# A convolution and focused-attention kernel: the batch loop of five engines written as hardware loops

## The chip, the cores and the metric

The kernel runs on one core of one Trainium2 chip. The metric is the device time of one execution in microseconds (us); lower is better. Five engines work side by side, each on its own list of instructions: TensorE (PE; its weight loads are listed apart as PEld), VectorE (DVE), ScalarE (ACT), GpSimd (POOL), and SyncE (SP), which here issues nearly all DMA transfers. They meet only through semaphores. A letter q behind an engine's name in a trace means its sequencer, the part that reads the instructions. It handles register, branch and semaphore instructions itself and hands the others to the engine.

## The reference

The input x is (16, 256, 64, 64) in float32. Two layers follow one another, each added to its input:

```
x = x + conv_layer(group_norm(x))
x = x + attention_layer(group_norm(x))
```

The first layer pools the normalised image, makes an angle for each of 8 groups and a modulation for each channel from it with two small perceptrons, rotates the group's 3x3 kernels by that angle for each of the 16 images, convolves and modulates. The second layer projects to queries, keys and values (256 channels, 8 heads), applies relu and a cube that keeps the norm ("focused" linear attention), forms the state of keys times values for each head, divides queries times state by queries times the sum of keys, adds a 5x5 depthwise convolution of the values, and projects back. All 16 images are treated alike and apart from each other, so the images are the batches b = 0 to 15 of the kernel.

## The kernel before

The kernel is written by hand, engine by engine, with a block of code for each (`block.sync`, `block.gpsimd`, `block.vector`, `block.scalar`, `block.tensor`). Float32 products are made of three float16 products, so each projection or convolution is a run of short matmuls on high and low halves.

The work is a software pipeline over images. While the attention layer of image b runs, the first layer of image b + 2 is computed, the statistics of image b + 3 are taken, and the normalised input of the attention layer of b + 1 is prepared. After a set-up that handles the first layers of images 0 and 1, every engine runs `batch(b, ahead)` for b = 0 to 15. The argument `ahead` is the number of images that still follow, at most 3, and decides with Python conditions which of the parts for later images are emitted; for the first 13 images it is 3.

In each batch TensorE goes through these stages:

- Keys and values, steps u = 1 to 7 of 512 pixels, two halves p each: `keys`, `values`, `accumulate_state`. Steps 1 to 4 stand in a hardware loop (`pe.Fori(1, 5)`) within each batch, VectorE likewise, and ScalarE has steps 1 to 7 in one. The rest is straight code.
- The depthwise convolution (`depthwise`, 32 channels), with small matmuls for the statistics of image b + 3 in between (`group_mean`, `group_spread`, `patch_mean`, `hidden`, `heads`).
- Queries, ten steps of two halves (`step_q`): attention, output projection, transposes, query projection, and one half of the convolution of image b + 2 (`convolve`). In the last two steps the keys and values of step 0 of the next image take the place of the query projection.

VectorE and ScalarE evacuate and process what TensorE writes; GpSimd makes the rotated kernels of image b + 2 (`rotation`, 27 operations, each waiting for the one before), the low halves for the convolution, and the input of the next attention layer. SyncE loads and stores in program order, each transfer or group of them behind a wait, with the image picked by `bass.ds(b, 1)` on the DRAM side.

Semaphores only count up, so each wait names a value that grows with b, as in these lines of TensorE and VectorE:

```python
pe.wait_ge(qt_rdy, b * PAIRS + 2 * u + p + 1 + QT_CR)
pe.wait_ge(z_rdy, 4 * (b * PAIRS + 2 * u + p) + Z_CR)
```

With b as a Python number these are constants in the instructions. A second wait ahead of one instruction becomes an instruction of its own for the sequencer, and `carry` puts an increment of an otherwise unused semaphore behind a wait, which also makes an instruction of it. With a loop register in the expression, the value is computed by register operations ahead of the wait; so it is already for u inside the inner loops.

Names in the rows below: F, VAB, T, PP and SM are PSUM banks (projections, values, state and transposes, output projection, convolution and small results); XHL is the attention input in halves; WQ, WP and BD are weights; K and VT are keys and values; line 1667 is the pair of matmuls at the head of a batch; line 266 is the increment in `carry`.

Of the kernel before, what the change touches and what calls it, by code (L numbers as in the profile page):

```python
# [5 lines left out]
def conv_then_focused_attention(  # L6
# [32 lines left out]
    B, C, N = out.shape[0], out.shape[1], out.shape[2] * out.shape[3]  # L39
# [25 lines left out]
    with ctx:  # L65
# [255 lines left out]
        def _(sp):  # L321
# [106 lines left out]
            def second_convolution():  # L428
                for g in range(3):
                    planes_after(1, g + 3, GROUPS + g + 1)  # L430
                sp.wait_ge(wt_in, 512)
                carry(sp)
                for g in (2, 3):
                    load_stats(2, g)
                for s in range(4):
                    sp.wait_ge(x1_out[s], X1_IN * 2)
                    carry(sp)
                for u in range(2):
                    load_unit(0, u)
                for g in range(GROUPS):  # L440
                    store_x1(1, g)
                    if g + 6 < GROUPS:
                        planes_after(1, g + 6, GROUPS + g + 4)
                    if g < 2:
                        for k in (4 + 2 * g, 5 + 2 * g):
                            sp.wait_ge(s0_rdy, 2 * (2 * GROUPS + k - 4) + 2)
                            carry(sp)
                            load_stats(2, k)
                    if 1 <= g <= 4:
                        pixels_after(1, g + 3)  # L450
                    if 3 <= g <= 5:
                        for u in (2 * g - 4, 2 * g - 3):
                            next_unit(0, u)
                sp.wait_ge(tp_rdy, CHUNKS)
                carry(sp)
                for s in range(4):
                    sp.wait_ge(x1_out[s], X1_IN * 4)
                    carry(sp)
# [95 lines left out]
            weights(0)  # L554
            first_convolution()
            second_convolution()
            for b in range(B - 3):
                batch(b, 3)
            for b in range(B - 3, B):
                batch(b, B - 1 - b)  # L560
# [5 lines left out]
        def _(pool):  # L566
# [80 lines left out]
            def attn_input(c, u, h):  # L647
                pool.wait_ge(h_rdy, c * 2 * NU + HALVES * u + h + 1)
                carry(pool)
                at = slice(u * UNIT, (u + 1) * UNIT)  # L650
                lo, hi = (XHL[:, a, h, at].rearrange("p (y m x) -> p y m x", y=4, m=4) for a in (1, 0))
                g_.tensor_tensor(lo, U[:, u % 2, h].rearrange("p m y x -> p y m x"), hi, ALU.subtract  # L652
                                 ).then_inc(l_rdy, 1)
# [12 lines left out]
            def batch(b, ahead):  # L666
                s1, s2 = ahead >= 1, ahead >= 2
                if s2:
                    rotation(b + 2)
                    conv_low(b + 2, 0)  # L670

                pool.wait_ge(fm_rdy, HD * (b + 1) + FM_CR)
                for u in range(NU + 1):
                    for p in range(2):
                        if u:
                            add_depthwise(b, u - 1, p)
                        if s2 and p == 1 and u + 1 < GROUPS:
                            conv_low(b + 2, u + 1)
                        if s1 and u >= 3:
                            attn_high(b + 1, u - 3, p)  # L680
                            attn_input(b + 1, u - 3, p)
                if s1:
                    pool.wait_ge(attn_full, (b + 1) * NT + AT_CR)
                    carry(pool)
                    ones()
                    for u in (NU + 1, NU + 2):
                        for p in range(2):
                            attn_high(b + 1, u - 3, p)
                            attn_input(b + 1, u - 3, p)
# [10 lines left out]
            for g in range(GROUPS):  # L700
                if g + 3 < GROUPS:
                    conv_low(1, g + 3)
                if g >= 4:
                    for u in (2 * g - 8, 2 * g - 7):
                        for h in range(HALVES):
                            attn_input(0, u, h)
            for b in range(B - 3):
                batch(b, 3)
            for b in range(B - 3, B):
                batch(b, B - 1 - b)  # L710
# [2 lines left out]
        def _(dve):  # L713
# [284 lines left out]
            def cube(n, p):  # L998
                dve.wait_ge(f_sq, 2 * (n + 1))
                dve.wait_ge(cube_used, n + 1)  # L1000
                dve.wait_ge(f_six, 2 * n + 2)
                v.tensor_tensor(K3[:, p, :], K2[:, p, :], F[p][:, :], ALU.mult).then_inc(f_cube, 1)  # L1002
# [246 lines left out]
            ratio(0, 0, S2, S6)  # L1249
            scale_k(0, 0)  # L1250
            cube(1, 1)
            for b in range(B - 3):
                batch(b, 3)
            for b in range(B - 3, B):
                batch(b, B - 1 - b)
# [2 lines left out]
        def _(act):  # L1258
# [52 lines left out]
            def sixths(n, p):  # L1311
                act.wait_ge(f_cube, n + 1 + CUBE_CR)
                for t in range(2):
                    a.activation(K2[:, p, t * C:(t + 1) * C], K3[:, p, t * C:(t + 1) * C], ACT.Square, scale=inv_a,  # L1314
                                 accum_out=S6[:, 2 * p + t:2 * p + t + 1]).then_inc(f_six, 1)
# [74 lines left out]
            def batch(b, ahead):  # L1390
                s1, s2 = ahead >= 1, ahead >= 2
                for p in range(2):
                    copy_v(b, 0, p)
                with act.Fori(1, NU) as u:
                    for p in range(2):
                        step_kv(b, u, p)
                norms(b * 2 * PAIRS + PAIRS - 1, 1, inv_a2)
                depthwise(b, ahead)
                if s1:
                    act.wait_ge(norm_rdy[1], b + 2)  # L1400
                for u in range(NU + 3):
                    for p in range(2):
                        step_q(b, u, p, alive(u), s1 and u >= 3, s1 and u == NU, s1 and u == NU + 1, s2)
# [57 lines left out]
            squares(1, 1)  # L1461
            norms(0, 0, inv_a2)
            sixths(1, 1)
            for b in range(B - 3):
                batch(b, 3)
            for b in range(B - 3, B):
                batch(b, B - 1 - b)
# [2 lines left out]
        def _(pe):  # L1470
# [91 lines left out]
            def values(b, u, p):  # L1562
                pe.wait_ge(v_lo, b * PAIRS + 2 * u + p + 1)
                project(b, u, p, VA, 2 * C)
# [172 lines left out]
            for p in range(2):  # L1737
                keys(0, 0, p)
                values(0, 0, p)
            for b in range(B - 3):  # L1740
                batch(b, 3)
            for b in range(B - 3, B):
                batch(b, B - 1 - b)
# [67 lines left out]
```

## Time and profile before

| | |
|---|---|
| time of the kernel, median of 3 runs | 3783.43 us (3779.93 to 3785.29) |
| the profiled execution | 3783.43 us, its span 3781.6 us |
| mean granted TensorE clock | 0.989 of full speed |
| TensorE busy | 3485.4 us, 92% |
| VectorE, ScalarE, GpSimd busy | 2762.7, 2658.7, 1606.0 us |
| instructions with a record | 84370 |
| moved by DMA | 515.10 MB |

The span is the time from the first to the last instruction in the trace of that execution, and all times in a trace count from its start. Busy times of engines overlap. The granted clock is the share of full speed that TensorE was given: 1.00 is 2.4 GHz, 0.5 is 1.2 GHz, and a number between them is a mean over the stretch. In a timeline a row has its start, its duration, the engine, the source line, the operation, the tile written and the tiles read, their shapes and a count; in brackets stands how long the engine was idle before it and what ended that.

### The profile page before, as it was taken

The numbers are of one execution on the slowest core, as the hardware profiler recorded it, in microseconds if no ns is written. First come the engines' busy times: TensorE is split into PE (matmuls) and PEld (weight loads), VectorE is DVE, ScalarE is ACT, GpSimd is POOL, SyncE is SP. The second block draws the span as 40 slices with busy tenths as digits, with TensorE's granted clock in tenths as the row PEclk, the third lists the DMA queues.
The fourth block names the chain that finished last, engine by engine and source line by source line (L and its number), as shares of the span: only waits on it lengthen the run. The fifth ranks groups of instructions, "written<-read, shape, count | busy, mean of one in ns | idle before, by whom it ended". The sixth has DMA issues, their size and how long they took to land.

```text
span 3781.6 us, 84370 instructions
## 1 busy us (share of the span) xinstructions
PE 3485.4 (92%) x27988; PEld 2840.5 (75%) x27988; DVE 2762.7 (73%) x6715; ACT 2658.7 (70%) x7096; POOL 1606.0 (42%) x1557
## 2 busy tenths in 40 slices
PE   1669999999999999999999999999999999999897
PEld 1238787877878778787877878787787878778786
DVE  7776876767787676777767677776767777575747
ACT  2347777777777777777867777776777777676775
POOL 5542553625345262544626254462625436250402
PEclk9889999999999999999999999999999999999999
DMA  6662634536354453635445363544626343360402
GB/s 222 207 194 68 188 114 143 156 108 190 104 171 118 142 170 97 192 113 161 122 141 176 92 191 120 150 130 124 196 80 192 118 148 113 109 181 1 119 6 79
DMA packets 559906, 515.10 MB, mean 136 GB/s; under 512 B 97600, under 2 KB 491968, under 8 KB 559552
## 3 DMA queue, kind: packets, MB, share of 16 engines
q1 hardware_dynamic: 555200, 508.99, 44.7%
q8 instruction: 199, 3.26, 0.4%
q10 hardware_dynamic: 4352, 1.57, 0.2%
q14 instruction: 155, 1.27, 0.1%
HBM read 351.06 MB, written 134.22 MB: 128 GB/s over the span
## 4 chain that ended last, share of the span: by engine, by line
PE 76%; DVE 10%; ACT 8%; issue 4%; DMA 1%; SPq 1%; POOL 0%; DVEq 0%; ACTq 0%; POOLq 0%
PE SM L1524 15%; PE F L1541 15%; PE VAB L1541 8%; PE PP L1632 7%; PE F L1580 6%; PE VAB L1580 6%; PE T L1552 5%; PE VAB L1610 5%; PE T L1601 3%; PE F L1543 2%; ACT K L1308 2%; PE T L1620 2%; PE VAB L1543 1%; DVE F L996 1%; DVE XR L1068 1%
## 5 line engine op out<-in xcount | busy, mean ns | idle before, releaser
L1541 PE MATMUL F<-WQ,XHL 128*128 128x256 f16 x6144 | 812.7, 273 | 15.9 <-ACT V L1345 15.9
L661 POOL TENSOR_TENSOR XR<-XR,V 128x512 f32<-128x512 f32 x256 | 325.8, 1273 | 904.3 <-DVE XR L1057 904.3
L1314 ACT ACTIVATE K<-K,SCAL 128x256 f32<-128x256 f32 x1024 | 514.0, 509 | 225.4 <-DVE K L1002 224.6
L636 POOL TENSOR_TENSOR SL<-PL,SL 128x1122 f16<-128x1122 f32 x112 | 259.9, 2320 | 970.5 <-DVE SL L970 970.5
L1541 PEld LDWEIGHTS F<-WQ,XHL 128*128 128x128 f16 (+1 forms) x6144 | 599.9, 98 | 89.6 <-issue 19.8
L1524 PE MATMUL SM<-SL,BD 128*128 128x512 f16 x2688 | 634.9, 385 | 0.0
L1308 ACT ACTIVATE K<-F,SCAL 128x256 f32<-128x256 f32 x1024 | 474.8, 469 | 215.3 <-DVE F L996 213.3
L1002 DVE TENSOR_TENSOR K<-K,F 128x512 f32<-128x512 f32 x512 | 350.4, 684 | 228.8 <-PE T L1552 112.3
L1524 PEld LDWEIGHTS SM<-SL,BD 128*128 128x128 f16 x2688 | 260.9, 97 | 284.2
L996 DVE TENSOR_TENSOR F<-F,FL 128x512 f32<-128x512 f32 x512 | 353.5, 690 | 144.5 <-PE F L1543 139.5
L1632 PE MATMUL PP<-XR,WP 128*128 128x256 f16 x3072 | 380.6, 274 | 46.1 <-DVE XR L1075 46.1
L1541 PE MATMUL VAB<-WQ,XHL 128*128 128x256 f16 x3072 | 407.9, 274 | 5.9 <-DVE V L1022 5.9
L1632 PEld LDWEIGHTS PP<-XR,WP 128*128 128x128 f16 x3072 | 298.3, 98 | 90.0 <-DVE XR L1075 54.9
L979 DVE SCALAR_TENSOR_TENSOR RX<-SM,MODC,RX 128x512 f32<-128x512 f32 x224 | 168.0, 750 | 228.3 <-PE SM L1524 228.3
L1541 PEld LDWEIGHTS VAB<-WQ,XHL 128*128 (+1 forms) x3072 | 301.9, 98 | 42.1 <-DVE V L1022 6.2
L1610 PEld LDWEIGHTS VAB<-KVS,VT 128*128 128x128 f32 x2048 | 266.3, 191 | 83.5 <-ACT VT L1356 52.3
L652 POOL TENSOR_TENSOR XHL<-U,XHL 128x512 f16<-128x512 f32 x256 | 297.0, 1162 | 56.2 <-POOL XHL L645 43.2
L1610 PE MATMUL VAB<-KVS,VT 128*128 128x132 f32 x2048 | 278.5, 279 | 38.2 <-ACT VT L1356 38.2
L1552 PE MATMUL T<-VT,K 128*128 128x129 f32 x2048 | 278.1, 278 | 37.7 <-DVE K L1014 37.6
L1552 PEld LDWEIGHTS T<-VT,K 128*128 128x128 f32 x2048 | 250.3, 192 | 49.7 <-DVE K L1014 46.4
L1543 PE MATMUL F<-BQ,ONES 128*128 128x256 f16 x1024 | 279.6, 273 | 0.0
L1580 PE MATMUL F<-V,TP 128*128 128x248 f16 (+1 forms) x2304 | 271.3, 271 | 0.0
(202 smaller groups left out, 6864.1 us busy)
## 6 DMA issues: line engine op xcount, KB each, us to landing
XR<-xr SPq DMA_DIRECT2D x132, 512.0 KB, 5.0
U<-x SPq DMA_DIRECT2D x256, 256.0 KB, 3.4
XR<-x SPq DMA_DIRECT2D x256, 256.0 KB, 4.1
out<-XR SPq DMA_DIRECT2D x256, 256.0 KB, 3.4
PL<-xp SPq DMA_DIRECT2D x112, 561.0 KB, 3.8
RX<-xr SPq DMA_DIRECT2D x118, 512.0 KB, 3.8
x<-RX SPq DMA_DIRECT2D x448, 128.0 KB, 2.8
BD<-RX SPq DMA_DIRECT2D x240, 96.0 KB, 2.2
```

The costliest lines, as they stand in the source:

```text
L661: g_.tensor_tensor(o, o, fm, ALU.add).then_inc(o_rdy, 2)
L996: v.tensor_tensor(f, f, fl, ALU.max).then_inc(f_max, 1)
L1002: v.tensor_tensor(K3[:, p, :], K2[:, p, :], F[p][:, :], ALU.mult).then_inc(f_cube, 1)
L1308: a.activation(K2[:, p, ts], F[p][:, ts], ACT.Square, scale=inv_a, accum_out=S2[:, 2 * p + t:2 * p + t + 1]).then_inc(f_sq, 1)
L1314: a.activation(K2[:, p, t * C:(t + 1) * C], K3[:, p, t * C:(t + 1) * C], ACT.Square, scale=inv_a, accum_out=S6[:, 2 * p + t:2 * p + t + 1] ...
L1524: ins = t_.matmul(conv_bank(c, q)[:, :], BD[:, j, HALVES * wa + h, sx, P * sy:P * (sy + 1)], half[:, xa, 16 * q + sy:16 * q + sy + 16, sx: ...
L1541: t_.matmul(o, XHL[:, xa, h, at], WQ[:, wa, h, c0:c0 + C], start=(k == 0), stop=False)
L1543: ins = t_.matmul(o, ONES[:, :], BQ[:, c0:c0 + C], start=False, stop=True)
L1552: ins = t_.matmul(T[h][:, 0:P + 1], K3[:, p, t * C + h * P:t * C + (h + 1) * P], VT[:, p, t, h, 0:P + 1], start=False, stop=False)
L1580: ins = t_.matmul(bank[:, lo:hi], TP[:, c, d, ta, :], V[:, c, va, lo + sh:hi + sh], start=(k == 0), stop=(k == 8))
L1610: ins = t_.matmul(VA[t][:, 0:HALVES * KVC].rearrange("p (g h f) -> p g h f", h=HALVES, f=HPH)[:, :, h], QT[:, p, h, t * P:(t + 1) * P], KV ...
L1632: ins = t_.matmul(PP[:, h * C:(h + 1) * C], WP[:, wa, kk, h * P:(h + 1) * P], OT[:, xa, kk, 2 * P * p:2 * P * (p + 1)].rearrange("p (y m x ...
```

## The change

The Python loop that emits the code of the first 13 batches becomes a hardware loop on each of the five engines. The body is emitted once, with b as a loop register, and executed 13 times. The last three batches stay as they were.

```diff
--- before.py
+++ after.py
@@ block.sync
-            for b in range(B - 3):
+            with sp.Fori(0, B - 3) as b:
                 batch(b, 3)
             for b in range(B - 3, B):
                 batch(b, B - 1 - b)
@@ block.gpsimd
-            for b in range(B - 3):
+            with pool.Fori(0, B - 3) as b:
                 batch(b, 3)
@@ block.vector
-            for b in range(B - 3):
+            with dve.Fori(0, B - 3) as b:
                 batch(b, 3)
@@ block.scalar
-            for b in range(B - 3):
+            with act.Fori(0, B - 3) as b:
                 batch(b, 3)
@@ block.tensor
-            for b in range(B - 3):
+            with pe.Fori(0, B - 3) as b:
                 batch(b, 3)
```

`Fori(start, end)` sets a register of that engine, runs the body, adds one, and jumps back to the body's first instruction while the register is below the end. Each engine has its own register and jumps on its own; nothing is synchronised between them at the jump. The inner loops over u stay inside the body.

## Rows read from the trace of the kernel before

**Rows 1.** The page, parts 1 and 3: span, TensorE, one instruction queue.
```profile
span 3781.6 us, 84370 instructions
...
PE 3485.4 (92%) x27988; PEld 2840.5 (75%) x27988; DVE 2762.7 (73%) x6715; ACT 2658.7 (70%) x7096; POOL 1606.0 (42%) x1557
...
q8 instruction: 199, 3.26, 0.4%
```

**Rows 2.** TensorE at the head of three batches: start, duration, line, tiles, count.
```profile
941.52 0.28 PE L1667 MATMUL T<-NOT,ONES 32*128 32x130 f16 x2
...
1163.60 0.28 PE L1667 MATMUL T<-NOT,ONES 32*128 32x130 f16 x2
...
1387.21 0.28 PE L1667 MATMUL T<-NOT,ONES 32*128 32x130 f16 x2
```

**Rows 3.** One batch by windows: busy us by engine, clock, DMA share, GB/s.
```profile
941.50:997.40 55.90, 55.90 (x509) 51.12 (x508) 45.90 (x86) 48.20 (x165) 36.78 (x46) 1.00 0.36 105
997.40:1002.40 5.00, 2.66 (x21) 2.05 (x20) 3.67 (x8) 2.48 (x8) 0.00 (x0) 1.00 0.02 3
1002.40:1036.00 33.60, 32.39 (x304) 29.25 (x302) 19.39 (x82) 19.51 (x35) 2.32 (x1) 1.00 0.44 143
1036.00:1149.00 113.00, 112.74 (x826) 84.79 (x826) 87.67 (x217) 82.89 (x207) 53.03 (x43) 1.00 0.58 171
1149.00:1163.60 14.60, 10.84 (x95) 9.24 (x95) 10.02 (x17) 11.48 (x30) 8.03 (x9) 1.00 0.40 110
```

**Rows 4.** An instruction queue in 1163.8:1387.4 and in 1174:1210.
```profile
q8 instruction: 12, 0.20, 0.4%
...
q8 instruction: 1, 0.02, 0.2%
```

**Rows 5.** The page, part 6: size, median us from issue to landing.
```profile
XR<-x SPq DMA_DIRECT2D x256, 256.0 KB, 4.1
...
BD<-RX SPq DMA_DIRECT2D x240, 96.0 KB, 2.2
```

**Rows 6.** Timeline of TensorE around the head of the batch at 1163.60.
```profile
1160.65 1.48 PE L1632 MATMUL PP<-XR,WP 128*128 128x256 f16 x12 [2.12 <-DVE XR L1075]
...
1165.35 0.82 PE L1541 MATMUL VAB<-WQ,XHL 128*128 128x256 f16 x6
```

**Rows 7.** Register operations on TensorE's sequencer: ns minimum, median, maximum.
```profile
L1541 PEldq FUSED_REGOPS  x1024: 46/46/51, 264.9 to 3613.2; - x171
```

**Rows 8.** Timelines of VectorE and ScalarE around the same head.
```profile
1162.17 0.75 DVE L1068 SCALAR_TENSOR_TENSOR XR<-PP,SCAL,XR 128x512 f32<-128x512 f32 x1 [0.27 <-PE PP L1632]
...
1163.65 0.74 DVE L1022 SCALAR_TENSOR_TENSOR V<-VAB,SCAL,V 128x512 f16<-128x512 f32 x1
...
1159.71 2.21 ACT L1299 ACTIVATE U<-U,PR 128x512 f32<-128x512 f32 x3
```

**Rows 9.** SyncE: timeline, and its longest wait (us, times, longest).
```profile
984.11 10.78 SPq L301 DMA_DIRECT2D BD<-RX  x16
...
SPq L266 <- POOL SL L636: 700.9, 98, 25.7
```

**Rows 10.** VectorE's mean and TensorE's use of it in the depthwise stretch.
```profile
1018.21 1.30 DVE L870 COPY GS<-MV 128x16 f32<-128x16 f32 x1
...
1019.73 0.30 PE L1481 MATMUL SM<-GS,MATS 128*128 128x16 f32 x2
```

**Rows 11.** ScalarE and TensorE at the end of the depthwise stretch.
```profile
1035.07 0.56 ACT L1345 ACTIVATE V<-VAB,DWB,SCAL 128x256 f32<-128x256 f32 x1 [0.40 <-PE VAB L1580]
...
1036.04 0.81 PE L1541 MATMUL F<-WQ,XHL 128*128 128x256 f16 x6 [1.01 <-ACT V L1345]
```

**Rows 12.** Window at the end of keys and values of the next batch.
```profile
1219.50:1229.50 10.00, 7.66 (x53) 6.15 (x52) 8.20 (x28) 3.95 (x11) 0.00 (x0) 0.83 0.20 55
```

**Rows 13.** A query step: VectorE's result and the matmuls that take it.
```profile
1084.61 0.74 DVE L1075 SCALAR_TENSOR_TENSOR XR<-T,SCAL,XR 128x512 f16<-128x512 f32 x1
...
1086.84 1.47 PE L1632 MATMUL PP<-XR,WP 128*128 128x256 f16 x12
```

## The prediction

> **What bounds the kernel now.** I began with the page's first part. TensorE is busy 92% of the span, no other engine above 73% [rows 1]. The start of one and the same matmul (line 1667, the first of a batch) in two batches then gives the batch: 1163.60 - 941.52 = 222.1 us [rows 2]. A table of windows splits it into five stretches [rows 3]: keys and values (55.9 us, TensorE busy all of it), the end of that stretch (5.0 us, busy 2.66), the depthwise convolution (33.6 us, busy 32.39), the queries with the next batch's convolution (113.0 us, busy 112.74) and the tail (14.6 us, busy 10.84). So a batch has some 7.6 us in which TensorE waits, and in the other 214.5 it sets the pace. An edit that slows another engine costs something only where TensorE already waits for it, or where the slack of the others is used up. An edit that holds TensorE up costs at once.
>
> **The change, part by part.** It removes no work. Thirteen copies of the batch body on each of five engines become one body run 13 times, with 12 jumps back per engine. It adds (a) the jumps back and what follows them in instruction loading, (b) what longer pauses do to TensorE's clock, (c) register arithmetic, since every semaphore value and every DRAM address that held b as a constant now comes from a register.
>
> (a) Loading. TensorE's instructions arrive as 16 KB packets: 199 of them, 0.4% of 16 engines' span, so 0.004 x 16 x 3781.6 / 199 = 1.2 us each [rows 1]. A batch of straight code takes 12 packets; a 36 us stretch almost wholly inside the inner loop takes one [rows 4]. A jump over two steps therefore reloads nothing, and a jump over 12 packets' worth of code is what this trace never shows. I bound it. Lower end: the head is still there, or its loading is hidden, 0. Upper end: packet and start-up together like a transfer of this kernel, from 2.2 us (96 KB) to 4.1 us (256 KB) from issue to landing [rows 5]; I take 2.5, near the smallest transfer, since 16 KB is smaller still. What covers it: the last wait that can stop TensorE's sequencer in a batch is ahead of the output matmuls at 1160.65, and behind it 12 + 14 matmuls run to 1163.6, 2.9 us of queued work [rows 2, 6]. The sequencer needs time to hand them over: two per matmul with the weight load, 52 in all, at no more than the 46 ns that one register operation takes [rows 7], so at most 2.4 us; I take half, 1.2. Then the pause is 1.2 + 2.5 + some 0.7 for the waits at the head of the next batch and for a queue that may not hold all 52, less 2.9: 1.5 us. At its worst it is 2.4 + 4.1 - 2.9 = 3.6. Times 12: 18 us, bounds 0 and 43.
> By the Trainium skill (Runtime: NRT & Kernel Launch, "Instruction fetch mechanics") each engine's instruction memory holds only two pages and a taken branch to a target outside them waits for a transfer; that speaks against this change and would rule out the lower end as far as "the head is still there". The 12 packets per batch agree that code is streamed, and no run here shows the jump.
>
> The other four engines jump too. VectorE's last instructions of a batch are `finish` at 1162.17 and a copy; behind them stands `low_v` at 1163.65, for which TensorE's second value projection waits (1165.35) [rows 6, 8]. A loading of 2.5 us from 1162.2 lets `low_v` start near 1164.7, 1 us late, which TensorE's own 1.5 us covers. If TensorE paused for nothing, up to 1 us per batch would show instead. ScalarE works from 1159.71 to 1161.92 at the batch's last three activations, which its sequencer has handed over well before [rows 8]; hidden, or at most 1 us under TensorE's own pause. GpSimd begins the rotation there; its weights are sent off from 984.11 for 10.78 us and are needed at 1036.04 [rows 9, 11], so 2 or 3 us vanish in 40; without that cover they would be 3 us per batch. SyncE: one of its waits alone makes 701 us of the span [rows 9]; an address from a register, even at 0.1 us for each of about 114 transfers of a batch, is 11 us of a queue that mostly waits. Were it not waiting, those 11 us would be on the path. The nearest place is the load of the statistics' last three tiles; there VectorE's mean is ready at 1019.51 and TensorE takes it at 1019.73 [rows 10], so 0.2 us of slack in the tightest batch.
>
> (b) The clock. Of 13 ends of the keys-and-values stretch, where TensorE waits 2.34 us in all, 11 show a granted clock of 1.00 as in [rows 3] and two, of which one stands here, 0.83, the mean of 10 us at 2.4 GHz with a part at 1.2 [rows 12]. The batch with the lower one lasts 1387.21 - 1163.60 = 223.6 us, 1.5 more [rows 2]. The tail, with a wait of 2.12 us and 3.76 in all, shows 1.00 [rows 3, 6]. A pause of 1.5 us more behind 2.9 us of work is milder than the first case, so I take 2 more such drops in 12: 3 us. Bounds: 0, and 12 x 1.5 = 18.
>
> (c) Registers. One such operation takes 46 ns on TensorE's sequencer [rows 7]. The kernel already holds a fair test: steps u = 1 to 4 of keys and values come from a loop with such arithmetic, u = 5 to 7 are straight. TensorE is busy through all 55.9 us of both kinds [rows 3], so where the sequencers are ahead, the arithmetic costs nothing, on the other engines too. In the query stretch the tightest link I found still has room: `low_out` ends at 1085.35 and its matmuls start at 1086.84 [rows 13]. A few times 0.1 us fits. It shows only behind a wait that ended last: after the depthwise convolution, ScalarE ends at 1035.63 and TensorE starts at 1036.04, some eight sequencer steps later [rows 11]; five semaphore values more are 0.23 us. Two more operations at the head of the depthwise stretch (0.1) and some two at the head of a batch (0.1) make, with 0.1 for the tail, 0.5 us per batch. Times 13: 6.5 us, bounds 0 and 13 x 1.2 = 16 (if each of the dozen hops in the waiting stretches takes a further 0.1).
>
> Sum: 18 + 3 + 6.5 = 27.5 us. The profiled execution itself took 3783.43 us, which is the median of the runs shown (its span is 3781.6); 3783.4 + 27.5 = 3811 us.
>
> **The rivals.** First, nothing measurable. All of the loading hides behind the 2.9 us of queued matmuls, or the head is at hand. It would need the hand-over and the loading to stay under 2.9 us together, and 1.2 + 1.2 do. Against it: the shortest transfer on the page takes 2.2 us. What is left is half of (c): 3787 us. The same by the skill's price of a branch (Advanced Engine Details and Errata, "Control Flow Timing", 108 ns for a compare-and-branch) would be 12 x 0.1 = 1.3 us in place of (a), an estimate; no row of this trace prices a branch.
> Second, much slower. The loading takes 4.1 us behind a late hand-over, the pause in the tail pulls the clock down in every batch, and registers show at each hop: 43 + 18 + 16 = 77, 3860 us. For it: the wait of 2.12 us is close by, and data packets fill the DMA engines just after the jump. Against it: in the inner loop TensorE never waits.
> Third, faster. The place is the end of the keys-and-values stretch, where the clock fell in 2 of 13 batches; with the jumps the pauses fall at other times, and both drops could go. Price: 2 x 1.5 = 3 us. It decides only if (a) and (c) together stay under 3 us: 3780 us. For more than 7.6 us gained, each batch would have to lose 0.6 us of its 7.6 of waiting, and nothing in the change starts any waited-for work earlier.
>
> **How the numbers follow.** Forecast (pause of 0.6 to 3 us per jump) 0.52; nothing measurable 0.2; much slower 0.23; faster 0.05, of which most is within the bound. A change of 0.2%, 7.6 us, is about what a measurement of this kernel can tell from none. Slower by more than that: 0.52 + 0.23, less a little for small pauses, 0.74; within 0.21; faster 0.05. The range reaches from 3783, the head held and a part of (c), to 3860, all upper ends; the forecast alone would be 3797 to 3835.
>
> **What would show it.** Right: TensorE idle some 1.5 us more ahead of the first matmul of each of 12 batches, with no engine named as the one waited for; about as many 16 KB packets as now; the keys-and-values and query stretches as long as now to 0.2 us; the stretch after the depthwise convolution 0.2 us longer. Wrong: a head-of-batch pause of zero, a query stretch longer than 113.0 us (registers on the path), or VectorE waiting for statistics' tiles (SyncE late). The prediction fails most easily in the size of the pause, which no row of this trace measures.

## The result, and the profile after

The looped kernel takes 3853.89 us (median of 4 runs, 3844.72 to 3858.24) against 3784.36 us (4 runs, 3779.93 to 3791.79) of the kernel before: ratio 1.0175, 95% interval 1.0162 to 1.0188. That is 69.5 us slower where 27.5 were forecast: the sign was right, the time lies inside the range given, and the size of the likeliest case was wrong by a factor of 2.5.

The page of the profiled execution (3851.68 us), its span, TensorE's line and the two instruction queues that grew; [rows 1] has the first three of before, where q14 has 155 packets and 1.27 MB:

```profile
span 3849.9 us, 94623 instructions
...
PE 3517.2 (91%) x27988; PEld 2858.2 (74%) x27988; DVE 2751.7 (71%) x6715; ACT 2660.8 (69%) x7096; POOL 1597.7 (42%) x1557
...
q8 instruction: 230, 3.77, 0.4%
q14 instruction: 275, 2.25, 0.2%
```

q8 is TensorE's queue and q14 serves the others: with TensorE alone looped (e1 below) only q8 grows, with the other four alone (e2) only q14. The same 27988 matmuls are issued. The span grew by 3849.9 - 3781.6 = 68.3 us. TensorE is busy 3517.2 - 3485.4 = 31.8 us longer and idle for the other 36.5. Equal matmuls that take longer are matmuls at a lower clock, so these two differences split the loss into clock and waiting. All experiments below are split in this way.

TensorE's back branch (line 1740), durations in ns as minimum, median, maximum, then the first and last start:

```profile
L1740 PEldq COMPARE_BRANCH  x13: 74/3634/4032, 495.3 to 3232.2; - x13
```

The 74 ns are those of the thirteenth, which falls through. A jump back takes TensorE's sequencer 3.6 us. The timeline at one head, as in [rows 6] (start, duration, line, tiles, in brackets the idle time before and what ended it), and the one branch in it:

```profile
1176.98 1.49 PE L1632 MATMUL PP<-XR,WP 128*128 128x256 f16 x12 [2.29 <-DVE XR L1075]
...
1179.06 0.82 PE L1541 MATMUL VAB<-WQ,XHL 128*128 128x256 f16 x6
1179.72 0.27 PE L1543 MATMUL VAB<-BQ,ONES 128*128 128x256 f16 x1
1181.74 0.28 PE L1667 MATMUL T<-NOT,ONES 32*128 32x130 f16 x2 [1.75 <-issue]
1182.73 1.46 PE L1541 MATMUL F<-WQ,XHL 128*128 128x256 f16 x6 [0.71 <-POOL XHL L645]
```
```profile
L1740 PEldq COMPARE_BRANCH  x1: 3502/3502/3502, 1178.0 to 1178.0; - x1
```

Read it as a sum. The last wait ends at 1176.98; the sequencer reaches the branch at 1178.0, 1.0 us later (1.2 were taken); the branch lasts 3.5 (2.5 were taken), and 0.2 later the first matmul of the batch starts, at 1181.74. The queued matmuls ended at 1179.99. The pause is 1.75 us, and another 0.71 follows. That second one is named for GpSimd, whose XHL was ready long before; what is there is the sequencer's work on waits and registers at the head. In the kernel before it lay under the queued matmuls, since the head's first matmul followed them without a gap. Then come six matmuls that last 1.46 us where the same six lasted 0.82 in [rows 6].

TensorE's waits over the whole span: line waited for, us in all, times, longest.

```profile
PE PP L1632 <- DVE XR L1075: 48.9, 33, 2.3
...
PE F L1541 <- ACT V L1345: 19.1, 16, 1.2
PE T L1667 <- issue: 18.9, 12, 2.2
...
PE F L1541 <- POOL XHL L645: 7.2, 10, 0.7
```

The kernel before has here, from the same view:

```profile
PE PP L1632 <- DVE XR L1075: 46.1, 32, 2.1
...
PE F L1541 <- ACT V L1345: 15.9, 16, 1.0
```

Two of the twelve second stops at the heads are listed in a row of their own:

```profile
PE F L1541 <- issue: 1.4, 2, 0.7
```

18.9 + 7.2 + 1.4 = 27.5 us are new at the heads, 2.3 per jump. The hop behind the depthwise convolution costs 3.2 more, the tail's wait for VectorE 2.8.

One batch by the five stretches of [rows 3] (busy us of PE, PEld, DVE, ACT, POOL, then clock, DMA share, GB/s), and a window on the first matmuls behind the jump:

```profile
954.60:1011.50 56.90, 56.00 (x508) 51.11 (x508) 45.01 (x85) 47.83 (x165) 34.38 (x43) 1.00 0.34 99
1011.50:1017.50 6.00, 3.64 (x20) 2.89 (x18) 4.16 (x8) 2.48 (x8) 0.00 (x0) 0.81 0.00 0
1017.50:1052.10 34.60, 32.94 (x303) 29.54 (x302) 19.08 (x81) 19.71 (x35) 2.32 (x1) 0.98 0.44 140
1052.10:1165.10 113.00, 112.83 (x826) 84.76 (x826) 87.52 (x217) 82.55 (x207) 53.03 (x43) 1.00 0.58 171
1165.10:1181.70 16.60, 10.90 (x94) 9.24 (x94) 10.11 (x17) 11.61 (x31) 9.62 (x11) 1.00 0.42 118
```
```profile
1182.60:1186.00 3.40, 3.27 (x16) 2.34 (x17) 0.09 (x2) 0.48 (x2) 2.52 (x6) 0.52 0.19 42
```

The query stretch is as long as before, 113.0 us, at the full clock. Keys and values, their end and the depthwise stretch are 1.0 us longer each, the tail 2.0. The clock falls to 1.2 GHz (granted clock 0.52) right behind the pause at the head, and again around the end of keys and values (0.81 here), where TensorE has waited for VectorE.

Windows around every head and every end of keys and values give the count. Behind all 12 jumps the window around the head has a granted clock below 1.00 (0.86 to 0.88), in the kernel before 1 of 12; of the 13 ends of keys and values 10 have it, before 2. That is 19 more, which at the 1.5 us of [rows 2] is 29 of the 31.8 us. At nine of the 12 heads the clock falls behind the pause. At the other three it falls ahead of it, on the wait of 2.29 us; there the queued matmuls run slower and leave a pause of only 0.5 to 0.7 us.

### The profile page after: what moved, and what is told of

It reads as the page before. It is cut to its first block, busy times and chain, and to the rows that moved or that the text cites. A ratio compares the mean times of both kernels' runs of the same rounds, so it can differ in the third digit from the quotient of the medians.

```text
span 3849.9 us, 94623 instructions
## 1 busy us (share of the span) xinstructions
PE 3517.2 (91%) x27988; PEld 2858.2 (74%) x27988; DVE 2751.7 (71%) x6715; ACT 2660.8 (69%) x7096; POOL 1597.7 (42%) x1557
## 4 chain that ended last, share of the span: by engine, by line
PE 74%; DVE 9%; ACT 7%; issue 6%; DMA 1%; POOL 1%; SPq 1%; DVEq 0%; ACTq 0%; POOLq 0%
PE F L1541 15%; PE SM L1524 15%; PE VAB L1541 7%; PE F L1580 6%; PE PP L1632 6%; PE VAB L1580 6%; PE T L1552 5%; PE VAB L1610 5%; PE T L1601 2%; PE F L1543 2%; ACT K L1308 2%; PE T L1620 2%; PE VAB L1543 1%; DVE F L996 1%; DVE K L1002 1%
## 5 line engine op out<-in xcount | busy, mean ns | idle before, releaser
L1541 PE MATMUL F<-WQ,XHL 128*128 128x256 f16 x6144 | 826.2, 276 | 27.6 <-ACT V L1345 19.1
```

The source lines that it names most:

```text
L1541: t_.matmul(o, XHL[:, xa, h, at], WQ[:, wa, h, c0:c0 + C], start=(k == 0), stop=False)
```

## The experiments

The experiments give the jumps or the pause to other engines and places, or announce the jumps with a hint. The split is taken from the profiled executions against that of the kernel before (span 3781.6, TensorE busy 3485.4). The last two columns count the places with a granted clock below 1.00: heads of batches 1 to 12 (from 8 us ahead of the first matmul to 4 behind it), and ends of keys and values of batches 0 to 12 (from 8 us ahead of the next stretch's first matmul to 2 behind it).

| kernel | ratio (95%) | TensorE busy, more us | idle, more us | low clock at heads, of 12 | at ends of keys and values, of 13 |
|---|---|---|---|---|---|
| before | | 0 | 0 | 1 | 2 |
| the change | 1.0175 (1.0162 to 1.0188) | 31.8 | 36.5 | 12 | 10 |
| e1 only TensorE looped | 1.0139 (1.0122 to 1.0155) | 26.5 | 29.9 | 11 | 4 |
| e2 only the other four looped | 1.0079 (1.0063 to 1.0095) | 16.7 | 19.3 | 4 | 8 |
| e3 all looped, prefetch hint | 1.0052 (1.0038 to 1.0066) | 11.4 | 10.5 | 6 | 1 |
| e4 straight, 36 increments at the head | 1.0201 (1.0186 to 1.0216) | 30.6 | 44.9 | 12 | 1 |
| e5 straight, 24 increments at the head | 1.0129 (1.0114 to 1.0145) | 22.0 | 25.3 | 10 | 3 |
| e6 straight, 24 in the query stretch | 1.0036 (1.0022 to 1.0050) | 7.6 | 6.0 | 6 | 1 |
| e7 the change, 12 matmuls ahead of the jump | 1.0223 (1.0206 to 1.0239) | 39.1 | 45.8 | 5 | 7 |
| e8 straight, 14 increments at the head | 1.0027 (1.0017 to 1.0037) | 4.7 | 11.9 | 2 | 5 |
| e9 the other four looped, hint | 1.0038 (1.0025 to 1.0052) | 10.5 | 11.9 | 5 | 2 |
| e10 only TensorE looped, hint | 1.0023 (1.0013 to 1.0032) | 10.3 | 5.2 | 1 | 3 |
| e11 only TensorE looped, jump moved | 1.0261 (1.0247 to 1.0275) | 45.8 | 59.4 | 10 | 4 |
| e12 all looped, hint, TensorE's jump moved | 1.0054 (1.0041 to 1.0068) | 19.4 | 17.1 | 7 | 3 |

The traces are one execution each, and small splits are rough. The profiled execution lies 11.4 us above the median in e12 (3819.95 against 3808.51), 5.5 in e9 and 4.4 in e8. Ahead of the first batch, where the edits change none of TensorE's work, the traces differ as well: the first head stands at 264.7 to 272.6 us. In e10 7.0 of the 15.5 us lie there; its looped batches took 5.3 us more, 2.9 of them busy.

The counts separate two sources. At the heads the clock is low 10 to 12 times where TensorE pauses there for a jump or for increments (the change, e1, e4, e5), and twice in e8, where the pause is gone. At the ends of keys and values it is low 7 to 10 times where the other four engines jump without a hint (the change, e2, e7), and 1 to 5 times elsewhere, though TensorE's wait there is no longer in e2 than before (30.7 and 30.5 us in the looped batches); how it comes about stays open. So does what lowers the clock at 4 to 10 heads in e2, e3, e6, e9, e11 and e12, where TensorE stands still at the head for no jump and no increments: the clock falls there behind the tail's own wait of 2.1 to 2.3 us, as it did once before.

**e1 and e2: whose jump.** In e1 only `block.tensor` has the loop; in e2 the other four blocks have it.

```diff
 # e1, in block.tensor only
-            for b in range(B - 3):
+            with pe.Fori(0, B - 3) as b:
 # e2: the same edit with sp, pool, dve and act, and none in block.tensor
```

> Only TensorE has the hardware loop over the 13 batches; the other four engines keep straight code. Theory A, TensorE's jump: the branch back takes 3.6 us, 2.9 us of it under queued matmuls, and the clock falls behind the pause, so nearly the whole loss of 69.5 us stays: 3845 to 3855 us. Rival B, the other engines' jumps (2.7 to 3.3 us each until their next instruction) or their register arithmetic set the loss: 3790 to 3810 us. If both contribute, the time divides them.

> The four other engines have the hardware loop, TensorE straight code. Theory A: their jumps cost VectorE up to 1 us per batch at the head, the rest is hidden: 3785 to 3800 us, no half-clock stretches beyond the few of the kernel before. Rival B: 3830 to 3850 us.

e1 came to 3836.45 us and e2 to 3814.18, with 3782.52 for the kernel before: 53.9 and 31.7 us. TensorE's jump is the larger part, as theory A had it, but a little under its range. For e2 theory A fell, and the rival's range was not reached either: the other engines' jumps cost 31.7 us where TensorE does not pause itself. The two sum to 85.6, more than the 69.5 of both together, so part of the one hides behind the other. What makes e2 slow is to be seen in the looped VectorE, here in the trace of the change around 1178.6 (line 1252 is its loop):

```profile
L1252 DVEq COMPARE_BRANCH  x1: 74/74/74, 1178.6 to 1178.6; - x1
L1252 DVEq FUSED_REGOPS  x1: 70/70/70, 1181.4 to 1181.4; - x1
```

The branch's own record is short, 74 ns, and the next instruction of the sequencer stands 2.8 us later. ScalarE's rows have 2.8 us (1177.5 to 1180.3), SyncE's 3.3 (1180.9 to 1184.2), GpSimd's 0.3 (1182.7 to 1183.0). In e2 that makes VectorE's `low_v` late, and TensorE waits for it at the batches' heads:

```profile
PE VAB L1541 <- DVE V L1022: 11.5, 10, 5.7
```

With one wait of 5.7 in the set-up this leaves 5.8 in 9 batches, 0.6 us each. VectorE's statistics come later too (in the looped batches TensorE waits 6.3 us for SB, 3.1 before), so does its XR in the tail (39.9 for 36.4), and the clock costs 16.7. In the trace of the change this line stands at 5.3 us, once: TensorE's own pause covers it there.

**e3: the same loops with the next fetch announced.** Each loop gets a prefetch hint at its head, an instruction that names the back branch.

```diff
-            with pe.Fori(0, B - 3) as b:
+            with nc.Fori(0, B - 3, engines=[pe.engine], hint_back_edge=True) as b:
 # the same for sp, pool, dve, act
```

3804.24 us, 21.7 over before: theory A held in time, the rival is out. Everything in the change is still there except the late code, one instruction per jump was added, and 69.5 - 21.7 = 48 us are gone. The branch takes 0.52 us, not under 0.3 as expected:

```profile
L1740 PEldq COMPARE_BRANCH  x13: 83/522/1040, 496.5 to 3183.8; - x13
```

At the head, TensorE has no gap left, but the clock falls on the wait ahead of the output matmuls in 7 of the 13 looped batches, the table's 12 heads and the next one (in the one shown they take 2.04 us, 1.48 in [rows 6]):

```profile
1166.09 2.04 PE L1632 MATMUL PP<-XR,WP 128*128 128x256 f16 x12 [2.29 <-DVE XR L1075]
```

**e4, e5, e8: a pause without a jump.** The kernel before, straight on all engines, with increments of the unused semaphore on TensorE's sequencer ahead of batches 1 to 12.

```diff
-                batch(b, 3)
+                for _ in range(PAUSE if b else 0):   # 36, 24 and 14
+                    carry(pe)
+                batch(b, 3)
```

> All straight code, no jump over a batch and no registers added; at the head of batches 1 to 12 TensorE's sequencer executes 36 semaphore increments, at about 0.1 us each a pause of 3.6 us like that of the branch. Theory A with the clock: an idle stretch of some 0.7 to 1 us behind the 2.9 us of queued work, and if such a pause by itself brings the clock down the time is 12 x (0.9 + 1.5) = 29 us over before, 3813 us, and more (up to 3830) if the clock also falls at the end of keys and values. Rival D, the clock falls only with the longer pause that the registers' 0.7 us add: 3795 us, with clock 0.99 as before.

> Straight code; 24 semaphore increments on TensorE's sequencer at the head of batches 1 to 12. The increments stood 0.151 us apart with 36 of them, so this is a pause of the sequencer of 3.6 us, the length of the branch in the changed kernel. Theory A: idle time of TensorE per batch 1.5 to 2.0 us more than before, and about 6.8 us at the half clock as in the changed kernel: 12 x (1.8 + 3) = 58 us, 3835 to 3845 us, near the kernel with TensorE alone looped (3836). Rival D, the clock falls in the changed kernel because of loading or registers: only 12 x 1.8 = 22 us, 3805 us, clock as before.

> As the pause of 24 increments at the head, with 14: 2.1 us of sequencer time, less than the 2.9 us of queued matmuls. The sequencer stood 1.3 us ahead of TensorE after the waits and register operations that it has at the head anyway, so by theory A at most 0.8 us shows per batch, with the clock falling in few: 3785 to 3800 us. Rival E, its length always shows: 12 x 2.1 = 25 us and more, 3810 us or above.

The size of e4 was off: each increment has a record of 51 ns, but they stand 0.15 us apart (37 of them, with one that belongs to the head, start between 1181.7 and 1187.3). So 36 hold the sequencer for 5.6 us, 24 for 3.7 and 14 for 2.2.

```profile
L267 PEldq EVENT_SEMAPHORE  x37: 51/51/51, 1181.7 to 1187.3; - x37
```

Then e4 (3858.91 us, beyond both expectations) is a pause of 3.5 us per batch, e5 (3833.92, 1 us under theory A's range) one as long as the jump, and e8 (3795.61, in theory A's range) one that the queued work nearly covers. Two lines of waits, of e4 and of e5:

```profile
PE T L1668 <- issue: 42.5, 12, 3.8
```
```profile
PE T L1668 <- issue: 20.1, 12, 1.8
```

e5 is the finding: no loop, no register, no code fetched anew, the sequencer held as long as by the branch, and 49.1 us lost (3833.92 - 3784.82) where e1 lost 53.9. The pause alone also brings the clock down: 22.0 us more busy time in e5, 26.5 in e1, with a low clock at 10 and 11 of 12 heads. In e8, with the pause gone and the edit otherwise the same, only 4.7 are left and 2 heads. In e4 the matmuls behind the pause run at half clock:

```profile
1187.20:1190.60 3.40, 2.99 (x15) 2.01 (x16) 0.00 (x0) 0.00 (x0) 2.21 (x8) 0.50 0.98 332
```

**e6: the same pause in the middle of the query stretch.** Straight code, 24 increments behind `convolve` of step u = 4, p = 1.

```diff
                     convolve(b + 2, u, p)
+                    if (u, p) == (4, 1) and 1 <= b <= 12:
+                        for _ in range(24):
+                            carry(pe)
```

> The same 24 increments, 3.6 us of sequencer time, not at the head of the batch but directly behind the twelve matmuls of convolve of query step 4, second half, in batches 1 to 12. Those matmuls take 0.22 us each. If the queue of handed-over matmuls is what covers a pause of the sequencer (theory A) and the sequencer is some 2.5 us or more ahead there, at most about 1 us per batch shows: 3783 to 3797 us. If a pause of the sequencer costs its length wherever it stands (rival E): 3825 us or more.

3799.03 us, 14.2 over before, just above theory A's range and far from rival E. The pause there is 0.4 us:

```profile
PE VAB L1610 <- issue: 4.2, 12, 0.4
```

Twelve convolution matmuls of 2.83 us in all stand queued there, behind others, so most of the 3.7 us is covered. The clock stays full behind this pause. The 7.6 us of busy time go with low clocks in six tails, some 60 us behind the edit.

**e7: more queued work ahead of the jump.** The change, with 12 further matmuls into SM behind the batch's last.

```diff
             with pe.Fori(0, B - 3) as b:
                 batch(b, 3)
+                pe.wait_ge(x1_rdy, 2 * GROUPS * (b + 3) + X1_CR)
+                for _ in range(12):
+                    t_.matmul(SM[:, 256:512], ONES[:, :], BQ[:, 0:C], start=True, stop=True)
```

> The changed kernel with 12 more matmuls of 128x256 (ONES and BQ into an unused half of the bank SM, results not read) at the end of the loop body, ahead of the jump. They are 1.3 us of queued work that covers as much of the branch. Theory A: TensorE does 1.3 us more per batch in time in which it stood idle, so by the pause alone the time is unchanged, and the shorter idle stretch keeps the clock up in some batches: 3825 to 3850 us, 5 to 25 us below the changed kernel. If the clock has nothing to do with the pause at the head: 3850 to 3870 us.

3869.52 us, 15.6 more than the change itself: theory A's range was missed. The queued work grew by 1.3 us, but the sequencer reached the branch as much later. The output matmuls start at 1185.44, the branch at 1187.8, 2.4 us later and not 1.0 as before, and the pause stays:

```profile
L1740 PEldq COMPARE_BRANCH  x1: 3827/3827/3827, 1187.8 to 1187.8; - x1
```
```profile
1188.29 1.47 PE L1744 MATMUL SM<-BQ,ONES 128*128 128x256 f16 x12
1191.94 0.22 PE L1667 MATMUL T<-NOT,ONES 32*128 32x130 f16 x1 [2.17 <-issue]
```

In the change and in e7 alike 2.0 us of queued matmuls are left when the branch begins. The first 52 instructions behind the wait were handed over in 1.0 us, the 24 added ones took 1.4, three times as long each. A queue that was full by then would do this, but no run varied it alone. The rival's number fits (3850 to 3870), though not its reason: the clock is low at 5 heads where the change has 12, at a mean pause of 2.0 us. Of the 39.1 us of busy time, 13 x 1.47 = 19 are the added matmuls themselves, which leaves 20 for the clock instead of 31.8; but idle time went from 36.5 to 45.8 us.

**e9 and e10: e2 and e1 with the hint.**

```diff
 # e9: in the blocks of sp, pool, dve, act; e10: in block.tensor only
-            for b in range(B - 3):
+            with nc.Fori(0, B - 3, engines=[pe.engine], hint_back_edge=True) as b:
```

> VectorE, ScalarE, GpSimd and SyncE are looped with the prefetch hint, TensorE is straight code. Without the hint this arrangement cost +30.7 us. Theory A: most of that is the late restart of VectorE and ScalarE (2.7 us) and SyncE (3.3 us) at the head of the batch, which the hint shortens, so what is left is register arithmetic on the hops that TensorE waits for: 5 to 15 us over before, with TensorE idle in the keys-and-values stretch back near 2.4 us per batch and 0.3 to 0.5 us more behind the depthwise convolution. Rival F: the cost of the four engines is the register arithmetic itself, which the hint does not touch: 25 to 32 us over before, idle in keys and values still 2.5 to 3.2 us.

> Only TensorE is looped, with the prefetch hint; the other four are straight code. Without the hint this cost +53.9 us. Theory A: the branch takes some 0.5 us instead of 3.5 and hides behind the queued output matmuls, the clock stays up, and TensorE's own register arithmetic shows only behind waits: 0 to 12 us over before. Rival F: TensorE's register arithmetic at the head of a batch is exposed by itself and brings half-clock stretches: 20 us or more over before.

Both came as theory A had it: 3800.31 and 3795.19 us against 3785.85, so 14.5 and 9.3 us. One detail of e9 missed: behind the depthwise convolution TensorE waits no longer than before (15.9 us). The 3.1 us there come with TensorE's own loop (19.0 in e1 and e10), those of the tail's wait for VectorE with the loops of the others (49.8 and 49.6 us in e2 and e9, 45.2 in e1 and e10, 46.1 before). In e9 TensorE's wait for `low_v` is back to the single one of the set-up, `DVE V L1022: 5.8, 1, 5.8`. TensorE's late code was thus worth 53.9 - 9.3 = 45 us, that of the other four 31.7 - 14.5 = 17 us; by themselves that is 62, together (e3) it was 48.

**e11 and e12: the jump at another place.** TensorE's loop body begins between query steps 4 and 5, so that its jump stands where e6 had its pause. In e11 the other engines are straight; e12 has them looped and every loop hinted.

```diff
-            for b in range(B - 3):
-                batch(b, 3)
+            batch(0, 3, 1)                        # up to query step 4
+            with pe.Fori(0, B - 4) as b:
+                steps(b, 3, 5, NU + 2)            # query steps 5 to the end
+                batch(b + 1, 3, 1)
+            steps(B - 4, 3, 5, NU + 2)
```

> Only TensorE is looped, without the hint, and its loop body begins between query steps 4 and 5 instead of at the head of a batch, so that the same jump back (12 times less one) falls where the queue is full and no wait has just ended. Theory A (place): the branch still takes 3.5 us and TensorE pauses about 0.7 to 1.5 us for it, but the work around it holds the clock up more often and the other engines run ahead meanwhile, so that part of the pause is given back in the tail: 10 to 25 us over before, against 53.9 with the jump at the head. Rival G (size): the cost is that of the pause and the clock wherever the jump stands: 45 us or more over before.

> All five engines looped with the prefetch hint, TensorE's loop body beginning between query steps 4 and 5. With the hint and the jump at the head the cost was 19.7 us over before. Theory A: the head of a batch then has no jump of TensorE at all, so that about half of that goes: 8 to 15 us over before. If the 19.7 us were register arithmetic alone (rival F), nothing changes: 18 to 22 us over before. Below before is not expected by either.

Theory A fell in both. e11 took 3886.82 us, 101 more than before, the slowest of all, where e6 with its 3.7 us at this place had lost 14. That is within rival G's 45 or more, but its reason, that the place does not matter, is refuted too: the jump at the head costs 53.9 (e1). The trace shows two reasons, the branch (line 1747) and a timeline around one:

```profile
L1747 PEldq COMPARE_BRANCH  x12: 74/5060/5972, 655.6 to 3205.3; - x12
```
```profile
656.17 2.83 PE L1524 MATMUL SM<-SL,BD 128*128 128x512 f16 x12
660.90 0.94 PE L1610 MATMUL VAB<-KVS,VT 128*128 128x132 f32 x6 [1.90 <-issue]
665.52 0.60 PE L1610 MATMUL VAB<-KVS,VT 128*128 128x132 f32 x2 [3.68 <-issue]
```

The branch takes 5.1 us instead of 3.6, and six matmuls later TensorE stands still once more, 3.7 us, again with nothing it waits for. The list of waits has 22 such stops:

```profile
PE VAB L1610 <- issue: 53.4, 22, 3.7
```

In the first 5 us of it the DMA engines are 0.71 busy with data; behind the jump of the change it was 0.14:

```profile
656.20:661.20 5.00, 3.10 (x16) 1.34 (x14) 3.85 (x9) 2.44 (x9) 3.52 (x3) 1.00 0.71 214
```
```profile
1177.40:1181.10 3.70, 2.59 (x24) 2.07 (x22) 2.39 (x3) 2.27 (x4) 3.34 (x5) 1.00 0.14 40
```

The record of TensorE's instruction queue shows what both stops wait for. In the change one packet starts 1.0 us behind the start of the branch and takes 1.1, and the branch ends 1.5 later (medians of 12 jumps). In e11 the packet starts 2.8 us behind it, takes 0.9, and the branch ends 1.4 later (11 jumps). The second stop ends 1.3 us (0.9 to 1.5) after the next packet has landed in each of the 11 cases. One short window for the change, whose branch begins at 1178.0, and two for e11, where it begins at 655.6, each with one packet's share of 16 engines over 0.2 us:

```profile
q8 instruction: 1, 0.02, 31.5%
...
q8 instruction: 1, 0.02, 27.7%
...
q8 instruction: 1, 0.02, 29.2%
```

They are 1178.9:1179.1, 658.1:658.3 and 663.0:663.2, and 31.5% of 16 x 0.2 us is 1.0 us. So both stops are late code, and what is longer in e11 is the time until the packet starts, not the packet. That data packets hold it up fits the shares of 0.71 and 0.14, but no run changes these alone. With the hint the stops are gone and the branch has a median of 372 ns, yet e12 (3808.51 us, 22.7 over, just above rival F's 18 to 22) is no better than e3 (21.7). So what e3 has left does not hang on where TensorE jumps. In e3's trace 2.5 us of it are the tail's wait for VectorE and 3.1 the wait behind the depthwise convolution (48.6 and 19.0 us in e3, 46.1 and 15.9 before), and 11.4 are clock.

No looped version beats the straight code, the nearest (e10) is 0.23% slower, and no run pointed to one that would.

## Why the prediction was wrong in size

**What bounds the kernel: right.** The query stretch takes 113.0 us before and after, the registers in it cost nothing; a pause of TensorE costs at once (e4, e5), and one that lies under queued matmuls little (e6, e8).

**Term (a), the loading, 18 us: the mechanism right, the load mis-sized.** The mechanism is shown from both sides, by the hint (e3, e10), which changes only when the code comes, and by a pause of equal length without a jump (e5). The hand-over was 1.0 us for 1.2, the cover 3.0 for 2.9, the 0.7 for the head 0.9. The load was 3.5 for the 2.5 that I took "near the smallest transfer, since 16 KB is smaller still". That argument from size was the failure: only 1.1 us of the branch are the packet, 2.5 lie before and behind it, and the whole is near the upper one of the bounds 2.2 and 4.1. Measured 27.5 us. (The upper bound of 3.6 us per jump also left out the 0.7 for the head that the likely case had.)
The Trainium skill (Runtime: NRT & Kernel Launch, "Instruction fetch mechanics") has a taken branch to code outside two pages wait for a transfer; the trace agrees, with 3.6 us, one packet inside each branch, and 31 more packets on q8, 2.6 per jump.

The prediction also said that no row of the trace of before prices a branch. One does: the inner loop's on TensorE, 64 in all, of which 48 jump back over one step and 16 fall through.

```profile
L1670 PEldq COMPARE_BRANCH  x64: 76/215/238, 280.2 to 3615.9; - x64
```

So 0.2 us is a branch to code at hand, 3.6 one to code that is not; the second number still stood in no row. The 108 ns of the Trainium skill (Advanced Engine Details and Errata, "Control Flow Timing") are above the 74 ns of a branch that falls through and below both kinds that jump; here the measurements decide.

**The other engines' jumps, "hidden": right in part.** The restart of VectorE was estimated at 2.5 us and is 2.8. Under TensorE's own pause the waits for it are hidden: the others' loops add 69.5 - 53.9 = 15.6 us without the hint and 21.7 - 9.3 = 12.4 with it, so in all their late code costs some 3 us there and the rest is in the loops themselves. Without that cover the price is not the "up to 1 us per batch" of the text, 12 us: e2 lost 31.7 in time, and 16.7 of the 36.0 in its trace are clock.

**Term (b), the clock, 3 us: the step that failed most.** The prediction called a pause "of 1.5 us more behind 2.9 us of work" milder than one wait of 2.34 us in all, and took 2 more falls. The trace shows 19 more, 31.8 us: 29 of the 42 us that the forecast lacked. The pause was weighed by itself, though it follows the tail's waits of 0.70 and 2.29 us by only 3 us; the fall stands behind the last of the three at 9 heads and behind the second at 3. In the kernel before, the end of keys and values had already lost its clock in 2 of 13 batches [rows 12], and a tail in 1 of 12, signs that little more was needed. The rival "much slower" had named exactly this, the tail's pause pulling the clock down in every batch, with 18 us at most for it; its bound of one fall per batch was too low, since the end of keys and values fell as well. Those falls go with the other engines' late code (8 in e2, 2 with the hint in e9), a path from their jumps to TensorE's clock that the prediction did not have.

**Term (c), registers, 6.5 us: as waits nearly right, in time too small.** The rest of the idle time is 36.5 - 27.5 = 9.0 us. The hop behind the depthwise convolution was put at 0.23 + 0.1 us a batch and measured 3.2 / 13 = 0.25 by its own line; the tail's 0.1 became 0.17 (2.29 for 2.12), and the waits for VectorE's SB in the looped batches went from 3.1 to 6.3 us. But with the late code gone the loops still cost 21.7 us (e3), beyond the upper bound of 16: the register arithmetic, what is left of the branch, and 11.4 us of clock. SyncE's addresses from registers do not show: TensorE has no new wait on a transfer, and VectorE's waits for the statistics' tiles, 26.1 us for 20.4, are 27.8 in e1, where SyncE is straight.

**The sum by measured terms:** 27.5 + 31.8 + 9.0 = 68.3 us, with 18, 3 and 6.5 forecast. The first two are measured, the third is what remains of the span's growth.

**The rivals.** Nothing measurable: out, the branch is 3.6 us. Faster: out. Much slower (3860): nearer the measured 3854 than the forecast was, by a load of 3.6 on the way to its 4.1 and by a clock beyond its 18 us, while the pauses were 27.5 us of its 43 and the registers' waits 9 of its 16.

## What to carry to other kernels

A loop saves nothing in time where straight code already streams in behind the work; what it costs is the pause of the sequencer at the jump less the work queued ahead of it, and then the clock behind that pause, which here cost as much again. Ask for a prefetch hint on the back branch before moving the jump or padding it (without the hint, both cost more here), and look in the trace for the gap behind each engine's branch, since the branch's own record may be short. Where TensorE has just waited, do not price a further pause by its length alone: a stretch that already loses its clock now and then may lose it every time.

## What the runs showed of the hardware that was not expected

- A taken back branch over a long body holds TensorE's sequencer 3.6 us (up to 4.0) in one place and 5.1 us (up to 6.0) in another; a near one 0.2 us. VectorE, ScalarE and SyncE restarted 2.8 to 3.3 us after theirs at the jump shown, GpSimd after 0.3, with branch records of 45 to 74 ns.
- The hint brings TensorE's branch to 0.52, 0.47 and 0.37 us in e3, e10 and e12.
- TensorE's far branch waits for one packet of code, which starts 1.0 us behind it in the change and 2.8 us in e11, and ends some 1.5 us after the packet. A second stop of up to 3.7 us can follow a few matmuls later, for the next packet (e11).
- Semaphore increments in a row on TensorE's sequencer stand 0.15 us apart, three times the length of their records.
- A pause of 1.6 to 1.7 us on average at the head of a batch (18.9 and 20.1 us in 12) brings the clock down to 1.2 GHz at 10 to 12 of 12 heads whether a jump or increments made it, with 22 to 32 us more of TensorE's busy time. With 12 more matmuls queued ahead of a pause of 2.0 us it came down at 5 (e7).
